# Row order of the bf16 q/k stacks in an attention and mixture-of-experts kernel: depth first and part second, in place of part first

## The chip, the cores and the metric

One Trainium2 chip, one core of it. The metric is the device time of one execution of the whole program, in microseconds (us); lower is better.

## The reference, cut to what matters

```python
x = x + attention(layernorm(x), ctx, ctx)      # x, ctx: (4, 512, 256) float32, 16 heads of depth 16
#   q = layernorm(x) @ Wq + bq ; k = v = ctx @ Wq + bq      (one projection for all three)
#   scores = q . k / 4 ; attn = softmax(scores) ; out = (attn @ v) @ Wo + bo
x = x + ffn(layernorm(x))
#   router: softmax over 8 experts, top 2 kept
#   expert: silu((x @ w1 + b1) * (x @ w3 + b3)) @ w2 + b2, inner width 352
#   plus one shared expert of the same form, on every token
```

Only the attention is touched by the change. Batches are independent there: 4 batches of 512 query and 512 context tokens.

## The kernel before, in words

Scores are needed to about float32 precision, but are computed by bf16 matmuls. So each of q and k is split into three bf16 parts whose sum is the float32 value: part 0 is the rounded value, part 1 the rounded rest, part 2 the rest of that. A product q.k is then approximated by the seven part pairs (0,0), (0,1), (0,2), (1,0), (1,1), (1,2), (2,0). With a depth of 16 the seven pairs make 7 x 16 = 112 rows (`SR`), which are laid on the partitions as one contraction: this is a **stack**. For each group `g` of 4 heads there is one stack of q and one of k (`q_st`, `k_st`, both in the tile `arena`), 2048 columns (4 heads x 512 tokens) of bf16 wide, so a row is 4 KB.

The work runs in these stages.

1. **Projection**, for each batch `b`: TensorE (PE) transposes tokens and context and multiplies by Wq, ScalarE (ACT) copies out (`k_evac` at L629, `q_evac` at L635), and VectorE (DVE) and GpSimd (POOL) make the parts (`project`, L842 to L859; `split`, L540 and L542). SyncE (SP) writes the parts to two DRAM scratch tensors, `q_parts` and `k_parts`, laid out (batch, part and group, depth, columns). That is `parts_out(b)`, L391, two transfers of 768 KB. The part buffers are two deep, so batch 3's parts may only be written when batch 1's have left (`dve.wait_ge(s_kd[b % 2], ...)` before L842).
2. **Stacks**: `stacks(b, g)` reads a group's rows back from DRAM into the stacks, with six transfers. Four of them fill 48 rows, 192 KB each (L399: one q part, three times over; L401: the three k parts); two fill the last 16 rows, 64 KB each (L403, L404). Together they are 896 KB. All six count up one semaphore, `s_st[g]`.
3. **Attention steps**, 16 in number: i = 4b + g. In step i PE computes for its group the scores (S2, L1394, contraction over 112 rows plus 2 rows that carry the negated row maximum), ACT takes their exponentials (L658), and PE multiplies them with v (L1341). In between PE computes the scores of the next but one unit a first time, transposed, only to find maxima (S1, L1317); DVE reduces them (L874, `nmax`). PE and DVE share a ring of 4 PSUM banks for S1. When a group's 16 maxima tiles are there, they are transposed (L1324) and copied to `mT` (L889).
4. **`mrow`**: SP moves `mT` into the two extra rows of the q stack, by two transfers of 4 KB (L426, 16 pieces of 256 B each). PE waits for both before the first S2 matmul of the step (`pe.wait_ge(s_mrow[g], 32 * (b + 1))`).
5. After attention: router, scatter of the tokens to blocks, 39 expert blocks (L1508, L1525), shared expert and output. Expert weights are loaded when attention's last read of `arena` is over.

Steps with g = 1 from batch 1 on also hold the output projection (L1330) of the batch before, those with g = 2 and g = 3 its next layer norm (L773, L811, on DVE).

**Order on the queue.** Every transfer named above is issued by SP, in program order: `parts_out(0)`, then, once both have landed, `stacks(0, 0)`, `stacks(0, 1)`, `parts_out(1)`, `stacks(0, 2)`, `stacks(0, 3)`, `parts_out(2)`, `parts_out(3)`; then a wait until all eight part transfers have landed; then `mrow` for steps 0 and 1. After that, in step i:

```python
mrow(b if g < NG - 1 else b + 1, (g + 1) % NG, ...)   # waits for mT of step i + 1
sp.wait_ge(s_s2, GH * TB * (i + 1))                   # all S2 matmuls of step i are done
stacks(b + 1, g)                                      # refills the stack of step i
```

so `stacks` is issued at the end of a step's S2 and the next `mrow` some way into the following step, behind it. The last four steps (batch 3) refill nothing.

The transfers as the built program carries them (step and count of each dimension, in elements of bf16):

```
L399  arena [46080, 48] [1, 1] [1, 2048]  <-  q_parts [0, 3] [2048, 16] [1, 2048]
L401  arena [46080, 48] [1, 1] [1, 2048]  <-  k_parts [131072, 3] [2048, 16] [1, 2048]
L403, L404  arena [46080, 16] [1, 2048]   <-  [2048, 16] [1, 2048]
L391  k_parts [512, 128] [65536, 6] [1, 512]  <-  128 partitions x 6 x 512
L426  arena [46080, 1] [128, 16] [1, 128] <-  mT [128, 16] [1, 1] [1, 128]
```

Of the kernel before, what the change touches and what calls it, by code (L numbers as in the profile page):

```python
# [18 lines left out]
def xattn_moe_kernel(nc, x, ctx_in, wq, bq, wo, bo, gate_wt, gate_b, w1, b1, w3, b3, w2, b2,  # L19
# [10 lines left out]
    B, S, D = x.shape  # L30
# [3 lines left out]
    DK = 16  # L34
    H = D // DK
    GH = 4
    NG = H // GH
# [18 lines left out]
    q_dram = nc.dram_tensor("q_parts", (B, 3 * NG, DK, GH * S), BF16).ap()  # L56
    k_dram = nc.dram_tensor("k_parts", (B, 3 * NG, DK, GH * S), BF16).ap()
# [3 lines left out]
    with ExitStack() as stack:  # L61
# [3 lines left out]
        def sem(name):  # L65
            return stack.enter_context(nc.semaphore(name))
# [35 lines left out]
        q_st = arena[:, 0:QK_N].bitcast(BF16).rearrange("p (g h s) -> p g h s", g=NG, h=GH)  # L102
        k_st = arena[:, QK_N:2 * QK_N].bitcast(BF16).rearrange("p (g h s) -> p g h s", g=NG, h=GH)
# [128 lines left out]
        s_st = [sem(f"s_st{g}") for g in range(NG)]  # L232
# [64 lines left out]
        SR = 7 * DK  # L297
# [51 lines left out]
        def _(sp):  # L349
# [17 lines left out]
            for g in range(NG):  # L367
                for j in range(GH):
                    h = GH * g + j
# [23 lines left out]

            def stacks(b, g):

                qd, kd = (dram[b].rearrange("(t g) d s -> g t d s", g=NG)[g] for dram in (q_dram, k_dram))
                for part in range(2):
                    rows = slice(3 * DK * part, 3 * DK * (part + 1))
                    sp.dma_start(q_st[rows, g, :, :].rearrange("p h s -> p (h s)"),  # L399
                                 qd[part:part + 1].to_broadcast([3, DK, GH * S])).then_inc(s_st[g], 16)  # L400
                    sp.dma_start(k_st[rows, g, :, :].rearrange("p h s -> p (h s)"), kd).then_inc(s_st[g], 16)  # L401
                rows = slice(6 * DK, 7 * DK)
                sp.dma_start(q_st[rows, g, :, :].rearrange("p h s -> p (h s)"), qd[2]).then_inc(s_st[g], 16)  # L403
                sp.dma_start(k_st[rows, g, :, :].rearrange("p h s -> p (h s)"), kd[0]).then_inc(s_st[g], 16)  # L404

            parts_out(0)
            load(2, 0, 1)
# [4 lines left out]
            for g in range(NG):  # L412
                stacks(0, g)
                if g == 1:
                    parts_out(1)
# [15 lines left out]
            def steps(b):  # L431
                last = isinstance(b, int) and b == B - 1
                offs, _ = batch_units(b)
                for g in range(NG):
                    i = NG * b + g
                    if not (last and g == NG - 1):
                        mrow(b if g < NG - 1 else b + 1, (g + 1) % NG,
                             ring_base(b) + offs[g] + step_units(g, *kinds(b, g)).index(("m", 0)))
                    if not last:
                        sp.wait_ge(s_s2, GH * TB * (i + 1))  # L440
                        stacks(b + 1, g)
# [1151 lines left out]
```

## Time and profile before

| | |
|---|---|
| runs | 611.25, 610.25, 603.41 us |
| median | 610.25 us |
| profiled execution, span from first to last instruction | 610.3 us |
| TensorE busy, share of the span | 522.4 us, 86% |
| VectorE busy | 392.9 us, 64% |
| mean granted TensorE clock | 0.923 |
| DMA, mean over the span | 101 GB/s |

The page of the profile gives the span alone as the profiled execution's own time. It equals the median within 0.1 us, so nothing lies around it that needs to be counted. Attention's steps run from 99.9 us to about 329 us; before that lie the projections and the first stacks, behind it the router and the experts.

### The profile page before, as it was taken

The page shows a single profiled execution, that of the slowest core. Times are in us where ns is not written, and L with a number is a line of the kernel's source. Part 1 is how long each engine was busy: PE and PEld are TensorE (multiplying, and loading weights), DVE is VectorE, ACT ScalarE, POOL GpSimd, SP SyncE. Part 2 cuts the span into 40 slices and gives each one's busy share as a digit, 9 for nine tenths or more (in the row PEclk, how much of TensorE's full clock was granted, in tenths as well). Part 3 has the DMA queues.
Part 4 walks back from the last instruction along what each step waited for, and adds up shares of the span by engine and source line. Part 5 has one row for each costly group of instructions (what it writes and reads, how often), then busy time and mean ns, then how long its engine had stood idle before and what let it go on. Part 6 is the DMA issues. An engine that isn't in the chain of part 4 may idle for free.

```text
span 610.3 us, 9502 instructions
## 1 busy us (share of the span) xinstructions
PE 522.4 (86%) x2297; PEld 270.5 (44%) x2298; DVE 392.9 (64%) x881; ACT 229.9 (38%) x477; POOL 112.6 (18%) x125
## 2 busy tenths in 40 slices
PE   5779376989899899898999698699999999999952
PEld 2444111222242223222345275367777777776521
DVE  6995796878789888995654836344444444443454
ACT  2333103756556555674653213123333233332220
POOL 1143450000000010010100277200000000000774
PEclk9889756989899999997999978799999999999977
DMA  7564261121122211210003995212121121110454
GB/s 241 141 199 166 87 223 50 47 76 60 62 64 68 80 54 63 75 61 25 2 1 107 392 371 191 77 45 65 64 60 60 60 69 60 60 61 34 128 156 129
DMA packets 47227, 61.59 MB, mean 101 GB/s; under 512 B 6905, under 2 KB 41570, under 8 KB 47202
## 3 DMA queue, kind: packets, MB, share of 16 engines
q1 hardware_dynamic: 44130, 52.90, 26.2%
q0 software_dynamic: 3072, 8.39, 4.3%
q8 instruction: 12, 0.20, 0.1%
q14 instruction: 13, 0.11, 0.1%
HBM read 41.48 MB, written 19.66 MB: 100 GB/s over the span
## 4 chain that ended last, share of the span: by engine, by line
PE 51%; DMA 13%; DVE 12%; SPq 8%; POOL 8%; issue 6%; ACT 2%; DVEq 0%; ACTq 0%; POOLq 0%
PE ps L1508 15%; PE ps L1525 8%; DMA arena<-mT 7%; PE ps L1341 7%; PE ps L1394 7%; POOL slot_rows L587 5%; PE ps L1317 5%; SPq L391 3%; POOL work L598 2%; PE ps L1517 2%; PE ps L1330 2%; DMA work<-block_results,place 2%; DVE nmax L874 2%; SPq L399 2%; DMA q_parts<-arena 2%
## 5 line engine op out<-in xcount | busy, mean ns | idle before, releaser
L874 DVE TENSOR_REDUCE nmax<-ps 128x1 f32<-128x512 f32 x256 | 162.1, 673 | 36.0 <-PE ps L1317 35.0
L658 ACT ACTIVATE arena<-ps 128x512 f32<-128x512 f32 x256 | 136.4, 599 | 125.3 <-PE ps L1394 124.1
L1394 PE MATMUL ps<-arena 114*128 114x512 bf16 x256 | 99.4, 398 | 21.1 <-DMA arena<-mT 17.2
L1317 PE MATMUL ps<-arena 112*128 112x512 bf16 x256 | 105.0, 417 | 12.0 <-DVE nmax L874 8.1
L1508 PE MATMUL ps<-arena,work 128*128 x312 | 107.4, 468 | 0.5 <-ACT work L722 0.5
L1394 PEld LDWEIGHTS ps<-arena 114*128 114x128 bf16 x256 | 25.2, 100 | 101.9 <-ACT arena L658 45.4
L1341 PE MATMUL ps<-arena 128*32 128x512 f32 x512 | 70.0, 619 | 0.5 <-DVE tA L896 0.5
L1508 PEld LDWEIGHTS ps<-arena,work 128*128 128x128 f32 x312 | 55.8, 193 | 22.7 <-issue 4.8
L598 POOL DMA_INDIRECT work<-block_results,place x32 | 30.3, 947 | 188.2 <-DMA block_results<-work 178.7
L1525 PE MATMUL ps<-arena,work 128*128 (+1 forms) x234 | 57.1, 379 | 0.7 <-ACT work L735 0.7
L1196 DVE TENSOR_TENSOR work<-ps,arena 128x352 f32<-128x352 f32 x39 | 20.5, 525 | 47.2 <-PE ps L1508 47.2
L1525 PEld LDWEIGHTS ps<-arena,work 128*128 128x128 f32 (+1 forms) x234 | 44.5, 190 | 13.1 <-issue 1.0
L728 ACT ACTIVATE work<-work 128x352 f32<-128x352 f32 x39 | 19.4, 497 | 76.1 <-DVE work L1200 76.1
L1317 PEld LDWEIGHTS ps<-arena 112*128 112x128 bf16 x256 | 25.7, 101 | 45.5 <-DVE nmax L874 23.0
L1194 DVE TENSOR_TENSOR work<-ps,arena 128x352 f32<-128x352 f32 x39 | 20.5, 525 | 36.2 <-PE ps L1508 35.6
L553 POOL COPY arena<-arena 128x256 f32<-128x256 f32 x16 | 11.0, 693 | 172.1 <-PE ps L1341 172.1
L1444 PE MATMUL ps<-work,sw_sb 128*128 128x512 f32 (+1 forms) x96 | 42.5, 595 | 0.0
L587 POOL DMA_INDIRECT slot_rows<-xn,slot x32 | 31.0, 968 | 24.4 <-DVE slot L1100 14.9
L1455 PE MATMUL ps<-sw_sb,work 128*128 128x256 f32 (+1 forms) x96 | 26.7, 444 | 9.4 <-ACT work L693 7.1
L733 ACT ACTIVATE work<-ps 128x256 f32<-128x256 f32 x39 | 15.0, 384 | 40.9 <-PE ps L1517 40.9
L685 ACT ACTIVATE work<-ps,sb_sb 128x512 f32<-128x512 f32 (+1 forms) x12 | 8.2, 686 | 53.8 <-PE ps L1444 53.8
L1455 PEld LDWEIGHTS ps<-sw_sb,work 128*128 128x128 f32 (+1 forms) x96 | 21.6, 229 | 15.3 <-ACT work L693 8.0
(153 smaller groups left out, 535.3 us busy)
## 6 DMA issues: line engine op xcount, KB each, us to landing
arena<-q_parts SPq DMA_DIRECT2D x32, 192.0 KB
arena<-k_parts SPq DMA_DIRECT2D x32, 192.0 KB
arena<-in_L_ffn_w SPq DMA_DIRECT2D x16, 352.0 KB
work<-slot_rows SPq DMA_DIRECT2D x39, 128.0 KB, 2.0
block_results<-work SPq DMA_DIRECT2D x39, 128.0 KB, 1.7
arena<-in_L_ffn_b SPq DMA_DIRECT2D x2, 1408.0 KB
xres<-in_x SPq DMA_DIRECT2D x4, 512.0 KB, 6.9
work<-in_ctx SPq DMA_DIRECT2D x4, 512.0 KB, 6.7
```

Of the source, the lines that this page charges most:

```text
L587: pool.indirect_dma_start(out=xs_dram, out_offset=bass.IndirectOffsetOnAxis(ap=slot[:, k, j:j + 1], axis=0), in_=xn[:, j, :], in_offset=No ...
L598: pool.indirect_dma_start(out=gath[:, j % 4, k, :], out_offset=None, in_=os_dram, in_offset=bass.IndirectOffsetOnAxis(ap=place[:, k, j:j + ...
L658: act.activation(probs[:, GH * (t % 2) + j, :], ps[:, BS2 + S2_BANK[n], :], ACT.Exp).then_inc(s_exp, 1)
L874: dve.tensor_reduce(nmax[:, par, u:u + 1], ps[:, BR + bank, :], AX_X, ALU.max, negate=True).then_inc(s_rc, 1)
L1194: dve.tensor_tensor(e_a[:, :], ps[:, 1 + 2 * par, 0:F], b13_sb[:, ex, 0:F], ALU.add).then_inc(s_dve, 1)
L1317: pe.matmul(ps[:, BR + bank, :], q_st[0:SR, slot_, j, P * c:P * c + P], k_st[0:SR, slot_, j, :], start=True, stop=True).then_inc(s_rp, 1)
L1341: ins = pe.matmul(ps[32 * j:32 * j + 32, BPV, :], v_grp[:, g % 2, t, j, :], probs[:, 4 * (t % 2) + j, :], start=(t == 0), stop=(t == TB - 1))
L1394: pe.matmul(ps[:, BS2 + S2_BANK[n], :], k_st[0:SR + 2, g, j, P * t:P * t + P], q_st[0:SR + 2, g, j, :], start=True, stop=True).then_inc(s_ ...
L1444: ins = pe.matmul(ps[0:rows, 2 * (n % 2) + half, :], sw13_sb[:, k, F * half + P * c:F * half + P * c + rows], x2T[:, b, k, :], start=(k == ...
L1455: ins = pe.matmul(ps[:, 6 + j // 2, D * (j % 2):D * (j % 2) + D], sh_hT[0:rows, c, P * j:P * j + P], sw2_sb[0:rows, c, :], start=(c == 0), ...
L1508: ins = pe.matmul(ps[:, 1 + 2 * par + half, 0:F], xbT[:, par, k, :], w13_sb[:, ex, k, F * half:F * half + F], start=(k == 0), stop=(k == K ...
L1525: ins = pe.matmul(ps[:, 6 + par, 0:D], e_hT[0:rows, par, c, :], w2_sb[0:rows, ex, c, :], start=(c == 0), stop=(c == FC - 1))
```

## The change: the order of the rows within a stack

Within each block of 48 rows, the rows stood part by part: 16 depths of one pair, 16 of the next, 16 of the third. Now they stand depth by depth: for each depth its three pairs. The same permutation is made in q and in k, so each row of the q stack still meets its own row of the k stack, and the sum over 112 rows has the same terms in another order. The last 16 rows and the two extra rows stay. No instruction is added, removed or moved on any engine; sizes, semaphores and waits are the same. What differs is the source side of L399 and L401 (L400 and L402 afterwards).

```diff
-                qd, kd = (dram[b].rearrange("(t g) d s -> g t d s", g=NG)[g] for dram in (q_dram, k_dram))
+                qd, kd = (dram[b].rearrange("(t g) d s -> g d t s", g=NG)[g] for dram in (q_dram, k_dram))
+                q_rows, k_rows = (st[0:SR, g, :, :].rearrange("p h s -> p (h s)") for st in (q_st, k_st))
                 for part in range(2):
                     rows = slice(3 * DK * part, 3 * DK * (part + 1))
-                    sp.dma_start(q_st[rows, g, :, :].rearrange("p h s -> p (h s)"),
-                                 qd[part:part + 1].to_broadcast([3, DK, GH * S])).then_inc(s_st[g], 16)
-                    sp.dma_start(k_st[rows, g, :, :].rearrange("p h s -> p (h s)"), kd).then_inc(s_st[g], 16)
-                rows = slice(6 * DK, 7 * DK)
-                sp.dma_start(q_st[rows, g, :, :].rearrange("p h s -> p (h s)"), qd[2]).then_inc(s_st[g], 16)
-                sp.dma_start(k_st[rows, g, :, :].rearrange("p h s -> p (h s)"), kd[0]).then_inc(s_st[g], 16)
+                    sp.dma_start(q_rows[rows, :],
+                                 qd[:, part:part + 1, :].to_broadcast([DK, 3, GH * S])).then_inc(s_st[g], 16)
+                    sp.dma_start(k_rows[rows, :], kd).then_inc(s_st[g], 16)
+                sp.dma_start(q_rows[6 * DK:SR, :], qd[:, 2, :]).then_inc(s_st[g], 16)
+                sp.dma_start(k_rows[6 * DK:SR, :], kd[:, 0, :]).then_inc(s_st[g], 16)
```

In the built program the sources become

```
L400  arena [46080, 48] [1, 1] [1, 2048]  <-  q_parts [2048, 16] [0, 3] [1, 2048]
L402  arena [46080, 48] [1, 1] [1, 2048]  <-  k_parts [2048, 16] [131072, 3] [1, 2048]
```

## Rows read from the trace of the kernel before

**Rows 1.** The page: busy times, GB/s in 40 slices of 15.3 us, shares of the chain

```profile
PE 522.4 (86%) x2297; PEld 270.5 (44%) x2298; DVE 392.9 (64%) x881; ACT 229.9 (38%) x477; POOL 112.6 (18%) x125
...
GB/s 241 141 199 166 87 223 50 47 76 60 62 64 68 80 54 63 75 61 25 2 1 107 392 371 191 77 45 65 64 60 60 60 69 60 60 61 34 128 156 129
...
PE 51%; DMA 13%; DVE 12%; SPq 8%; POOL 8%; issue 6%; ACT 2%; DVEq 0%; ACTq 0%; POOLq 0%
```

**Rows 2.** Chain of waits, 86 to 127 us: start, duration, what

```profile
86.86 10.40 DMA q_parts<-arena
...
98.08 1.71 DMA arena<-mT
...
117.81 8.51 DMA arena<-mT
```

**Rows 3.** Waits: who waited for whom, us in total, times, longest

```profile
PE ps L1394 <- DMA arena<-mT: 17.2, 7, 5.4
```

**Rows 4.** Timeline of PE: start, duration, line, operation, [idle before <- releaser]

```profile
99.88 0.58 PE L1394 MATMUL ps<-arena 114*128 114x512 bf16 x1 [5.43 <-DMA arena<-mT]
...
126.37 0.39 PE L1394 MATMUL ps<-arena 114*128 114x512 bf16 x1 [2.08 <-DMA arena<-mT]
...
196.26 0.39 PE L1394 MATMUL ps<-arena 114*128 114x512 bf16 x1 [0.50 <-DMA arena<-mT]
...
254.18 0.39 PE L1394 MATMUL ps<-arena 114*128 114x512 bf16 x1 [1.86 <-DMA arena<-mT]
...
281.19 0.61 PE L1394 MATMUL ps<-arena 114*128 114x512 bf16 x1 [2.85 <-DMA arena<-mT]
```

**Rows 5.** Windows from one step's last S2 matmul to the next's; last window begins step 13

```profile
core 0: us, PE busy (x) PEld busy (x) DVE busy (x) ACT busy (x) POOL busy (x), PEclk, DMA share, GB/s
111.15:123.11 11.96, 11.81 (x66) 3.36 (x65) 10.82 (x22) 8.46 (x17) 1.25 (x2) 1.00 0.21 67
123.11:138.84 15.73, 13.51 (x66) 3.62 (x65) 11.37 (x22) 8.69 (x17) 1.25 (x2) 0.89 0.20 69
150.80:166.75 15.95, 13.67 (x70) 3.88 (x72) 11.47 (x23) 8.95 (x18) 1.25 (x2) 0.89 0.20 68
194.50:207.32 12.82, 12.13 (x66) 3.55 (x65) 12.82 (x37) 8.48 (x17) 1.25 (x2) 1.00 0.22 68
207.32:223.33 16.01, 13.65 (x70) 3.62 (x73) 12.27 (x25) 8.50 (x17) 1.25 (x2) 0.89 0.19 65
251.07:265.24 14.17, 12.12 (x66) 3.54 (x65) 12.97 (x37) 8.47 (x17) 1.25 (x2) 1.00 0.21 72
281.19:292.00 10.81, 10.78 (x41) 4.15 (x41) 6.84 (x15) 4.56 (x8) 1.25 (x2) 0.71 0.00 1
```

**Rows 6.** Timeline of SP's queue, 111 to 124 us: start, duration of issuing

```profile
111.15 0.79 SPq L399 DMA_DIRECT2D arena<-q_parts  x1
...
114.98 0.41 SPq L404 DMA_DIRECT2D arena<-k_parts  x1
117.19 1.21 SPq L426 DMA_DIRECT2D arena<-mT  x2
123.11 0.80 SPq L399 DMA_DIRECT2D arena<-q_parts  x1
```

**Rows 7.** Timeline of SP's queue in the first stacks

```profile
51.22 6.88 SPq L391 DMA_DIRECT2D q_parts<-arena  x1
```

**Rows 8.** Timelines of ACT, PE and DVE around the last projection

```profile
60.84 1.27 ACT L629 ACTIVATE work<-ps,bq_sb 128x512 f32<-128x512 f32 x2 [4.55 <-POOL work L542]
63.31 1.04 PE L1297 MATMUL ps<-ident,work 128*128 128x128 f32 x8
66.04 0.69 DVE L842 CAST arena<-work 128x1024 bf16<-128x1024 f32 x1 [4.23 <-DMA k_parts<-arena]
66.65 1.28 DVE L845 COPY arena<-ps 128x512 f32<-128x512 f32 x2
86.51 9.66 DVE L874 TENSOR_REDUCE nmax<-ps 128x1 f32<-128x512 f32 x16 [0.33 <-PE ps L1317]
```

**Rows 9.** Windows: one with many part transfers, one of step 0's start

```profile
88.00:90.00 2.00, 1.95 (x5) 0.30 (x3) 2.00 (x4) 0.00 (x0) 0.00 (x0) 0.65 0.83 293
99.90:103.00 3.10, 3.10 (x8) 1.12 (x9) 1.83 (x4) 1.79 (x3) 0.00 (x0) 0.50 0.00 0
```

## The prediction

> **What bounds the kernel now.** I read first the page's busy times and its chain. PE is busy 86% of the span, and the chain that ended last lies 51% on PE; but 13% of it, some 79 us, is DMA [rows 1]. So the question is which DMA, and whether the changed one. The chain in order of time answers: around the attention stage its long DMA pieces are `q_parts<-arena`, 10.40 us, and `arena<-mT`, 8.51 us at 117.81 [rows 2]. Neither is a stack transfer. But an `mT` transfer moves 4 KB, and the one at 98.08, with nothing beside it, landed in 1.71 us [rows 2]. What makes it five times as long is what it queues behind.
>
> SP's timeline shows that: six stack transfers are issued from 111.15 to 115.4, the two `mT` transfers at 117.19, and the next stack transfers only at 123.11 [rows 6]. The `mT` landing at 126.33 (117.81 + 8.51) is therefore 15.2 us behind the first stack issue. The third thing is the DMA column of the windows: in the step 111.15 to 123.11 the mean busy share of the 16 engines is 0.21, and 0.19 to 0.22 in all the other steps with stacks [rows 5]. 3 of 16 is 0.19. Three engines that work without a pause, and thirteen that stand idle, give just that. The four 48-row transfers hold 768 of the 896 KB and have a source whose outermost dimension counts 3. 256 KB on each of three engines in 15.2 us is 17 GB/s on each. The `mT` transfers are cut in 16 pieces over the engines; the pieces that fall on the three busy ones wait for all the stack rows ahead of them. This is the step of the argument that matters most, and the trace shows it by the share alone.
>
> A rule bears on this. The Trainium skill, page "DMA: Bandwidth & Descriptors", section "Why a DMA increments its semaphore by 16 and not by 1", says that a transfer is spread over the largest number of engines up to 16 that divides the slowest dimension, not counting ones, of both source and destination. By that rule, the trace agrees: 3 and 48 give 3 (0.19), and after the change 16 and 48 give 16.
>
> PE pays for it. It waits for `mT` seven times, 17.2 us in all [rows 3]: 5.43 before step 0, and six more times, of which 2.08, 0.50, 1.86 and 2.85 are shown [rows 4]; the two others, before steps 4 and 8, are the rest, 2.2 each. And after a wait of 2 us its granted clock falls to half (1.2 GHz in place of 2.4) for a while: in step 2 the mean is 0.89 of 15.73 us, so 3.5 us at half clock, which loses 1.7 [rows 5]. Wait and clock, 2.08 + 1.7 = 3.8, are exactly what step 2 (15.73) takes over step 1 (11.96), which has the same work and no wait. That pair of rows is the best price in the trace.
>
> **The change part by part.** No instruction moves; six transfers stay six. What changes is the time from a stack's issue to its landing.
>
> *Issuing.* A 48-row transfer takes SP 0.7 to 0.8 us, a 16-row one, whose outermost count is 16 already, 0.41 [rows 6]. Between them lies what is to be expected; I take no change, 4.2 us for the six. Up to 0.4 us more for each of four would move the `mT` issue not at all, as 1.8 us lie between.
>
> *Draining.* Lower bound: 896 KB at 293 GB/s, the rate of the window in which part transfers keep 83% of the engines busy [rows 9], is 3.1 us, which hides behind the 4.2 us of issuing. Upper bound: 15.2, as now. By the present rate for one engine, 56 KB at 17 GB/s is 3.3 us. I take 5.5 us from first issue to last landing. In a step it hardly matters: `mT` must be in 2.1 us earlier (2.85 at the worst wait), so any drain below about 12 us removes all the waits. With 5.5, `mT` issued 6.0 us after the first stack finds empty queues and lands in about 2 us, at 119 to 120, where PE wants it at 124.3.
>
> *Steps, at PE.* The prices by step:
> - step 2: 15.73 becomes 11.96, 3.8 saved. Step 4: 15.95 becomes 11.96, 4.0 saved [rows 5]. DVE was busy 11.4 us in each, just below 11.96, so it does not bind.
> - step 7: the 0.50 wait saves nothing, as DVE is busy 12.82 of 12.82 us [rows 5].
> - step 8: 16.01. PE would need 11.96, but DVE comes in late from step 7 and was busy 12.27. I take 12.3, 3.7 saved.
> - step 11: 14.17 with a wait of 1.86, DVE busy 12.97 [rows 4, 5]. 1.2 saved.
> - step 13: the wait of 2.85, and behind it 10.81 us at a mean clock of 0.71, so 6.3 us at half, 3.1 lost [rows 4, 5]. Maxima work is still in this step, but DVE is busy only 6.84. 5.9 saved.
>
> The sum is 3.8 + 4.0 + 0 + 3.7 + 1.2 + 5.9 = 18.6 us.
>
> *Before the steps.* Here the stacks hold up two more things. First, the transfers of the parts of batch 1 queue behind two groups of stacks; SP itself stands 6.88 us at issuing one of them [rows 7]. DVE waits 4.23 us for the landing of k's, at 66.04, since it may not overwrite the buffer [rows 8]. What is late next: ACT has batch 3's k ready at 60.84 + 1.27 = 62.1, so the cast could go 3.9 earlier; but the copy of v behind it (L845) needs PE's transposes, which end at 64.35, so its two copies end at about 65.0, not 67.93. That is 2.9 saved for everything behind on DVE. Second, the `mT` transfers of step 0 stand on SP behind a wait until all parts have landed, which is at 97.26 [rows 2]; PE is done with its maxima work 5.43 us before step 0 begins [rows 4]. With short queues the last parts are issued at about 72 and land by 80; DVE's first maxima are ready at about 83, so `mT` lands near 86, while PE works on the second group's scores until 91.5. The wait goes whole: 5.4 saved. Together 8.3 us, and step 0 starts at about 91.5.
>
> Is that given back in step 0? DVE's second group of maxima ends at 96.17 [rows 8], so 93.3 afterwards, behind PE's start. Its 16 maxima of step 0 take 0.6 us each, so it ends at some 104; PE, 11.3 us after 91.5, at 102.8, some two units ahead, which the ring of four allows. PE starts at half clock now, 0.50 [rows 9]; it may start at full clock then, or not. I count 0, with plus or minus 1.5 for it.
>
> Behind attention all shifts as it is: stacks are over, and expert weights wait for attention's end.
>
> Sum: 18.6 + 8.3 = 26.9. 610.3 - 26.9 = 583.4 us. The median of the runs is 610.25, so it is the same there; I say 583. As the three runs reach from 603.4 to 611.3, I allow 7 us downward for that alone.
>
> **The rivals.**
>
> *A, DVE takes over.* In steps 5 to 8 DVE is busy nearly as long as PE would need without waits, and in steps 7 and 11 it fills the step [rows 5]. If the ring of four banks does not even this out, each step of batches 0 to 2 takes DVE's 12.8 rather than 11.96, and the gain of steps 2, 4 and 8 falls by 0.9 each, and step 11's goes; with another 3 us lost at the start of the steps, where DVE runs late, the gain is 26.9 - 2.7 - 1.2 - 3 = 20, so 590 us. For it: DVE at 12.82 of 12.82. Against it: steps 1 and 2 with 10.8 and 11.4.
>
> *B, only the steps gain.* The parts still land late, because now their own 16 engines all hold stack rows before them, where thirteen were free. In the 58 us from the first stack issue to step 0 the slices of the page read 87 to 223 GB/s, which is 9 MB in all [rows 1]; at its mean of 155 GB/s this fills the time. Then 8.3 turns into 0 to 3: 26.9 - 6.8, again 590 us. Against it: 293 GB/s are reached beside working engines [rows 9].
>
> *C, the change doesn't spread the rows.* If the number of engines is not set by the outermost count but for instance by the destination or by the part, all stays: 610, or 603 at the low run. Against it are the 16-row transfers' short issue and the 0.19 to 0.22 share, which the destination's 48 rows would not give.
>
> *D, slower.* Sixteen engines read one 4 KB row three times over in a row, and the rows of all of them lie side by side in 64 KB of DRAM. If these reads hold one another up, all 16 engines, not three, are blocked for `mT`. Each engine has 14 rows in a step (12 and 2), and now 66, at 0.24 us each. The point from which it decides is 15.2 / 14 = 1.1 us a row, 4.6 times as long as now. At 6 times, a step's stacks drain in 20 us, longer than a step; twelve steps would take 20 in place of 13 to 14 on average, some 70 us more: 680 us. No row speaks for it.
>
> **How the numbers follow.** The forecast, 583 (577 to 588 by its own terms): 0.63. A or B, about 590: 0.25. C, no change: 0.06. D or another loss: 0.02. The remaining 0.04 is a larger gain than summed, by the clock at step 0 and in the projections, under 575. The range goes from 575 to 596: the low side takes the 7 us of the fast run among the three, the high side A and B together in part. Two per cent, about what a measurement of this kernel can tell from no change, is 12 us, so faster begins below 598. Faster: 0.63 + 0.25 + 0.04 less 0.02 for A and B together, 0.90. Same: 0.08. Slower: 0.02.
>
> **What the profile of the changed kernel would show.** The DMA share in the first six microseconds of a stack's issue stands at 0.4 to 0.8 and near 0 in the rest of the step, with about the same 67 GB/s over the step. The landing of `mT` is about 2 us everywhere, and PE's waits for it are gone, but for small ones. Steps 2 and 4 take 12.0 us, and the granted clock is 1.00 in them. DVE's wait for `k_parts<-arena` is gone, and step 0 starts at 91 to 92. SP's 6.88 us at L391 shrinks below 1. The forecast is wrong if the share stays at 0.19 (C), if steps 2 and 4 take 12.8 with DVE full (A), or if step 0 starts after 95 (B).

## The result, and the profile after

| | before | after |
|---|---|---|
| median of the runs | 609.0 us (603.41 to 611.25, 4 runs) | 586.2 us (584.52 to 588.08, 4 runs) |
| span of the profiled execution | 610.3 us | 585.7 us |
| TensorE busy, share of the span | 86% | 89% |
| mean granted TensorE clock | 0.923 | 0.931 |
| ratio after / before | | 0.9672, 95% interval 0.9631 to 0.9712 |

The profiled execution of the changed kernel had a time of its own of 587.67 us, 2.0 more than its span. In every later execution of either kernel the time lies 2.0 us above the span too. If it did so in the profiled execution before, that one took 612.3 us, above the highest of the four runs of before, and the front page's remark that nothing lies around the span does not hold; this matters below.

The page after. The chain's DMA share fell from 13% to 5%, where [rows 1] stood; before step 0, the rates in slices 3 to 5 are higher (209, 252 and 209 GB/s where there were 199, 166 and 87), and in slice 6 it is over (84 in place of 223):

```profile
PE 518.4 (89%) x2297; PEld 269.6 (46%) x2298; DVE 392.8 (67%) x881; ACT 229.1 (39%) x477; POOL 112.8 (19%) x125
...
GB/s 246 152 209 252 209 84 2 76 107 73 65 64 65 63 64 81 89 21 2 1 29 376 364 249 150 39 61 63 63 63 63 63 63 59 66 50 31 144 155 132
...
PE 57%; DVE 16%; POOL 9%; issue 7%; DMA 5%; ACT 3%; SPq 1%; DVEq 0%; POOLq 0%; ACTq 0%
```

The windows by step, which answer to [rows 5] (same cut, from one refill's issue to the next; the first is step 0 from its first matmul; the last two are the halves of step 1). Behind PEclk stand the busy share of the 16 DMA engines and GB/s:

```profile
91.64:103.12 11.48, 11.20 (x50) 3.50 (x48) 10.87 (x22) 8.13 (x15) 0.00 (x0) 0.86 0.01 3
103.12:115.08 11.96, 11.81 (x66) 3.35 (x65) 10.83 (x22) 8.47 (x17) 1.26 (x2) 1.00 0.31 78
115.08:127.05 11.97, 11.82 (x66) 3.36 (x65) 11.10 (x22) 8.47 (x17) 1.25 (x2) 1.00 0.33 79
139.01:151.06 12.05, 11.96 (x70) 3.47 (x71) 11.17 (x23) 8.62 (x18) 1.26 (x2) 1.00 0.34 78
178.82:191.82 13.00, 12.26 (x66) 3.48 (x65) 13.00 (x37) 8.47 (x17) 1.25 (x2) 1.00 0.27 73
191.82:203.92 12.10, 12.02 (x70) 3.49 (x73) 12.10 (x25) 8.50 (x17) 1.25 (x2) 1.00 0.31 77
231.65:244.66 13.01, 12.27 (x66) 3.49 (x65) 13.01 (x37) 8.47 (x17) 1.25 (x2) 1.00 0.28 71
103.12:109.10 5.98, 5.98 (x34) 1.72 (x33) 5.11 (x12) 4.16 (x9) 0.64 (x1) 1.00 0.61 153
109.10:115.08 5.98, 5.83 (x33) 1.63 (x32) 5.72 (x12) 4.31 (x9) 0.62 (x1) 1.00 0.01 3
```

Two things stand out. A refill is now a burst: 0.61 of the engines' time in the first half of a step, 0.01 in the second, where it was 0.2 without end. And steps 2, 4 and 8 take 11.97, 12.05 and 12.10 us in place of 15.73, 15.95 and 16.01, at full granted clock.

SP's timeline, as in [rows 6] and [rows 7]:

```profile
48.83 0.54 SPq L391 DMA_DIRECT2D q_parts<-arena  x1
...
103.12 0.59 SPq L400 DMA_DIRECT2D arena<-q_parts  x1
...
106.29 0.41 SPq L404 DMA_DIRECT2D arena<-k_parts  x1
109.16 1.18 SPq L426 DMA_DIRECT2D arena<-mT  x2
115.08 0.59 SPq L400 DMA_DIRECT2D arena<-q_parts  x1
```

The timelines of DVE and PE around the start, as in [rows 8] and [rows 4]. DVE no longer waits for a DMA at L842, and PE begins step 0 with no idle time before it:

```profile
61.86 0.69 DVE L842 CAST arena<-work 128x1024 bf16<-128x1024 f32 x1 [0.33 <-ACT work L629]
63.67 1.29 DVE L845 COPY arena<-ps 128x512 f32<-128x512 f32 x2 [1.12 <-PE ps L1297]
...
91.64 0.63 PE L1394 MATMUL ps<-arena 114*128 114x512 bf16 x1
```

No wait of PE for a DMA stands in the attention steps any more.

### The profile page after: what moved, and what is told of

Read it like the earlier page. It is cut to its first block, busy times and chain, and to the rows that moved or that the text cites. A ratio compares the mean times of both kernels' runs of the same rounds, so it can differ in the third digit from the quotient of the medians.

```text
span 585.7 us, 9502 instructions
## 1 busy us (share of the span) xinstructions
PE 518.4 (89%) x2297; PEld 269.6 (46%) x2298; DVE 392.8 (67%) x881; ACT 229.1 (39%) x477; POOL 112.8 (19%) x125
## 4 chain that ended last, share of the span: by engine, by line
PE 57%; DVE 16%; POOL 9%; issue 7%; DMA 5%; ACT 3%; SPq 1%; DVEq 0%; POOLq 0%; ACTq 0%
PE ps L1508 16%; PE ps L1341 9%; PE ps L1525 8%; PE ps L1394 8%; DVE nmax L874 5%; PE ps L1317 5%; POOL slot_rows L587 5%; POOL work L598 4%; PE ps L1517 2%; ACT arena L658 2%; PE ps L1330 2%; DMA xres<-in_x 2%; PE ps L1499 2%; PE ps L1274 2%; DMA work<-block_results,place 1%
## 5 line engine op out<-in xcount | busy, mean ns | idle before, releaser
L1317 PE MATMUL ps<-arena 112*128 112x512 bf16 x256 | 102.9, 409 | 8.4 <-DVE nmax L874 7.4
L1394 PE MATMUL ps<-arena 114*128 114x512 bf16 x256 | 97.1, 390 | 3.7 <-ACT arena L658 2.5
L553 POOL COPY arena<-arena 128x256 f32<-128x256 f32 x16 | 11.1, 694 | 147.2 <-PE ps L1341 147.2
```

Source lines behind the costliest of these rows:

```text
L1317: pe.matmul(ps[:, BR + bank, :], q_st[0:SR, slot_, j, P * c:P * c + P], k_st[0:SR, slot_, j, :], start=True, stop=True).then_inc(s_rp, 1)
L1394: pe.matmul(ps[:, BS2 + S2_BANK[n], :], k_st[0:SR + 2, g, j, P * t:P * t + P], q_st[0:SR + 2, g, j, :], start=True, stop=True).then_inc(s_ ...
```

## The experiments

Eleven runs were made: seven further kernels, and the kernel before, the changed kernel (twice) and e1 once more. Since two of the terms below come from single traces, here first all traces cut at the same places (us): start of step 0 at PE; from there to the first refill's issue; from the issue of the first to that of the last of the 12 refills, which is steps 1 to 11; from there to the first load of expert weights; the rest; the span.

| kernel | step 0 starts | step 0 | 12 refills | steps 12 to 15, router | rest | span |
|---|---|---|---|---|---|---|
| before | 99.88 | 11.27 | 154.09 | 64.03 | 281.0 | 610.3 |
| before, second trace | 100.33 | 11.78 | 147.54 | 62.78 | 281.6 | 604.0 |
| after | 91.64 | 11.48 | 141.54 | 60.25 | 280.8 | 585.7 |
| after, second trace | 91.66 | 11.82 | 141.58 | 58.15 | 280.6 | 583.8 |
| after, third trace | 91.69 | 11.87 | 141.55 | 58.15 | 280.9 | 584.2 |
| e1, half of the transfers | 88.87 | 11.48 | 141.54 | 60.96 | 282.0 | 584.9 |
| e1 again | 88.90 | 11.49 | 141.57 | 58.16 | 281.4 | 581.5 |
| e2, 16 rows each | 92.85 | 11.87 | 141.54 | 58.15 | 280.7 | 585.1 |
| e3, first filling only | 89.16 | 12.08 | 152.32 | 61.65 | 281.7 | 596.9 |
| e4, refills only | 102.42 | 11.29 | 141.54 | 59.40 | 281.5 | 596.2 |
| e5, mT from GpSimd | 94.67 | 12.03 | 149.42 | 60.82 | 283.3 | 600.2 |
| e9, eight engines | 91.09 | 11.48 | 141.56 | 60.98 | 281.5 | 586.6 |
| e8, after and mT from GpSimd | 90.35 | 11.55 | 141.51 | 63.76 | 283.4 | 590.6 |

Wherever the refills are spread, they take 141.5 us, to 0.1 us, in nine traces of six kernels: there PE (and DVE in the g = 3 steps) sets the pace and no DMA.

A second measure serves below: the trace's semaphore events tell when the last increment of a refill arrives. Counted from the refill's first issue, that is 13.7 to 15.7 us in the kernel before, 6.7 to 7.1 in the changed kernel, 10.3 to 10.9 in e1, 8.6 to 9.6 in e2 and 9.9 to 11.1 in e9.

**Is it a matter of how many rows are spread?**

```diff
 for part in range(2):
-    sp.dma_start(q_rows[rows, :], qd[:, part:part + 1, :].to_broadcast([DK, 3, GH * S]))...
-    sp.dma_start(k_rows[rows, :], kd)...
+    if part == 0:   # as the changed kernel
+        ...
+    else:           # as the kernel before: "g t d s" and to_broadcast([3, DK, GH * S])
+        ...
```

> The first 48 rows of each stack depth first (source outermost count 16), the second 48 part first (count 3). Theory (queueing: mT waits only while the three engines are still draining stack rows): the backlog on each of the three engines halves, drained about 7.6 us after the first stack issue, well before the 12 to 13 us at which PE wants mT. All waits for mT are gone, steps 2 and 4 take 12.0 us, step 0 starts within 2 us of the changed kernel's 91.6. Whole: ratio to before 0.965 to 0.972, about 587 to 591 us. Rival (the gain goes with the share of rows that are spread): half the gain, ratio 0.983, about 599 us, with waits of about 1 us left in steps 2 and 4.

Measured: 585.6 us median against 607.9, ratio 0.963 (0.958 to 0.968). Once more, beside the changed kernel on one chip, below. The steps with refills are as in the changed kernel; DVE waited 1.1 us for `k_parts<-arena`. The rival falls: half the backlog is as good as none. The time is not proportional to it; only what comes later than PE wants it counts. Two expectations missed without harm: a refill landed after 10.3 to 10.9 us, not 7.6, and step 0 began at 88.9 us, 2.8 before the changed kernel's, where 2 were allowed. With the second goes a difference of the clock: from 42 to 50 us, in the projections, PE's granted clock was 1.00 in both traces of e1, and 0.79, 0.62 and 0.60 in the three of the changed kernel.

**Is it the order of the rows, or the spread?**

```diff
-for part in range(2): ... 48 rows, source outermost count 3 ...   # the kernel before
+for n, (qt, kt) in enumerate(((0, 0), (0, 1), (0, 2), (1, 0), (1, 1), (1, 2), (2, 0))):
+    sp.dma_start(q_rows[DK * n:DK * (n + 1), :], qd[qt]).then_inc(s_st[g], 16)
+    sp.dma_start(k_rows[DK * n:DK * (n + 1), :], kd[kt]).then_inc(s_st[g], 16)
```

> Rows part first as in the kernel before, but each 48-row transfer cut into three of 16 rows (outermost count 16 on both sides), 14 transfers of 64 KB a stack in place of 6. Theory (only the spread over engines matters, not the order of rows): the same waits vanish, step 2 takes 12.0 us, ratio 0.965 to 0.972; SP issues for 14 x 0.41 = 5.7 us instead of 3.7, which just fits ahead of the mT issue. Rival (the row order matters, or the reading of one row three times by one engine): as the kernel before, 1.00, or a busy share of the DMA engines that differs clearly from the changed kernel's 0.31 to 0.34 a step.

Measured: 586.8 us, ratio 0.965 (0.960 to 0.970). Rows stand part first as in the kernel before, and the gain is whole. In its second window the DMA share is the changed kernel's too:

```profile
116.68:128.64 11.96, 11.81 (x66) 3.36 (x65) 11.08 (x22) 8.46 (x17) 1.25 (x2) 1.00 0.31 79
```

So the order of rows is only the means. The expected 5.7 us of issuing were not quite met: it was 7.7 us, from 116.68 to 124.4, which put `mT`'s issue 1.7 us later in that step than in the changed kernel, and it was still in time.

**How many engines does an outermost count give?**

```diff
+for o in range(0, DK, 8):          # 24 rows, source outermost count 8
+    sp.dma_start(q_rows[rows, :], qd[o:o + 8, part:part + 1, :].to_broadcast([8, 3, GH * S])).then_inc(s_st[g], 16)
+    sp.dma_start(k_rows[rows, :], kd[o:o + 8]).then_inc(s_st[g], 16)
```

> Depth first, each 48-row transfer cut into two of 24 rows with a source outermost count of 8. Theory (the outermost count is the number of engines): during the drain the mean busy share is at most 0.5 of the sixteen, against 0.19 with a count of 3 and up to 0.95 with 16; each of the eight holds 24 rows, drained within 7 us of the first issue; no waits for mT, steps as in the changed kernel. Rival (the row order alone makes the spread): a share over 0.6 somewhere in the drain.

Measured: 588.63 us in one execution, steps as in the changed kernel. Windows of its drain, in which only 24-row transfers run:

```profile
117.00:120.00 3.00, 3.00 (x18) 0.84 (x17) 2.87 (x8) 2.18 (x5) 0.63 (x1) 1.00 0.40 134
120.00:121.00 1.00, 1.00 (x8) 0.26 (x9) 1.00 (x3) 1.00 (x3) 0.00 (x0) 1.00 0.38 139
```

0.40 lies under the 0.5 of eight engines. The changed kernel in the drain of the same refill:

```profile
117.00:118.50 1.50, 1.50 (x11) 0.45 (x11) 1.50 (x4) 1.50 (x4) 0.00 (x0) 1.00 1.03 229
118.50:120.00 1.50, 1.50 (x13) 0.35 (x6) 1.37 (x4) 0.72 (x2) 0.63 (x1) 1.00 0.91 240
```

In the microsecond behind the two windows of e9 the share was 0.69, above the rival's bound of 0.6; but there the two 16-row transfers and `mT` run, which are on all engines. So the share speaks for the theory, but is no clean test.

The semaphore events are one. Each of the twelve refills left 96 landing increments in the changed kernel, 16 for each of its six transfers. It left 48 in the kernel before and 104 in e9. Take off 16 for each of the two 16-row transfers, and 4 are left for each transfer with a source count of 3, and 9 for each with a count of 8: the count and one more. That one more comes early: in the first refill of the kernel before these are the four at 112.35, 113.16, 113.90 and 114.65 us, each some 1.1 to 1.2 us behind an issue. Of the other 44, the first 26 have come by 117.19 us, 13 for each 16-row transfer, and the last 18, three for each of the six transfers, come from 117.20 to 125.78. `mT` shows the same three engines: of the 32 increments of its two transfers in step 1, 26 had come by 119.58 us, and the last six came from 125.00 to 126.33.

The rule that the prediction took from the Trainium skill, page "DMA: Bandwidth & Descriptors", section "Why a DMA increments its semaphore by 16 and not by 1", gives 3, 8 and 16 engines for the three kernels; by that rule, the trace agrees. The expectation that e9's refills drain within 7 us was missed (9.9 to 11.1 to the last increment); PE never waited for them.

**Which part of the gain comes from where?** e3 calls the new `stacks` for batch 0 only, e4 for the refills only:

```diff
-                stacks(0, g)
+                stacks_depth(0, g)      # e3
-                        stacks(b + 1, g)
+                        stacks_depth(b + 1, g)      # e4
```

> Depth first only in the first filling of the four stacks (batch 0), part first in all the refills during the steps. Theory: only the part before step 0 gains: step 0 starts at 91.6 as in the changed kernel, steps 2, 4 and 8 keep 15.7 to 16.0 us. 8 us less than before: ratio 0.987, about 601 us. Rival (DVE and PE make up for the late start during the steps, so that the early part is worth nothing by itself): 1.00. Second rival (the start is worth more, since the backlog at the start also sets the phase of the later waits): 0.98 or less.

Measured: 599.0 us, ratio 0.981 (0.974 to 0.988).

> Depth first only in the refills during the steps, part first in the first filling. Theory: step 0 starts at 99.9 as before, steps 2, 4, 8 take 12.0 to 12.1 us, step 13 has no wait: 16 to 18 us less than before, ratio 0.971 to 0.975, about 593 us. The gains of e3_first and this one sum to that of the changed kernel. Rival (DVE binds once waits are gone): steps of 12.8 us and a ratio of 0.98 or more.

Measured: 597.0 us, ratio 0.981 (0.976 to 0.986). The waits that are left, e3 first, then e4 (who waited for whom, us in total, times, longest):

```profile
PE ps L1406 <- DMA arena<-mT: 10.4, 8, 2.5
```

```profile
DVE arena L854 <- DMA k_parts<-arena: 8.6, 1, 8.6
PE ps L1406 <- DMA arena<-mT: 5.4, 1, 5.4
```

Each half does what was said: e3 starts step 0 early, at 89.2 (2.5 before the changed kernel, again with the clock at 1.00 from 42 to 50 us), and keeps the waits in the steps; e4 has no waits in the steps (141.54) and starts at 102.4. The two gains, 1.9% and 1.9%, sum to 3.8%, within the uncertainty of the 3.3% and 3.5% that were measured for the whole. Each is clear of no change; whether it reaches 2% is open. Of the expected sizes, e3's 8 us (ratio 0.987) lies just within the interval, and the medians differ by 8.9; the second rival, a start that is worth more, is neither shown nor excluded. e4's 16 to 18 us is too much: the interval ends at 0.976, and the medians differ by 10.9. Its rival, DVE that binds at 12.8 us a step, is not the cause, since its steps take 141.54 us like those of the changed kernel. The table has the reason: the kernel before, cut at the same place, takes 154.09 us in one trace and 147.54 in another.

**Is before's trace typical?**

> The kernel before once more, for a second trace. Theory: waits for mT again, 11 to 18 us in the steps and before step 0, but spread otherwise over the steps when the start is shifted; the time from first to last refill 148 to 156 us, against 141.5 without waits. This makes the 603 to 612 us of the runs before. Rival (each wait stands where it stood): steps 2, 4, 8 at 15.7 to 16.0 again, and the spread of the runs comes from elsewhere.

Measured: 605.98 us, in one execution; 147.54 us from the first refill to the last, just under the 148 to 156 expected. The rival falls. From PE's timeline in this second trace of the same code, six of its ten waits:

```profile
100.33 0.59 PE L1394 MATMUL ps<-arena 114*128 114x512 bf16 x1 [5.19 <-DMA arena<-mT]
126.62 0.39 PE L1394 MATMUL ps<-arena 114*128 114x512 bf16 x1 [1.37 <-DMA arena<-mT]
139.34 0.39 PE L1394 MATMUL ps<-arena 114*128 114x512 bf16 x1 [0.69 <-DMA arena<-mT]
152.42 0.39 PE L1394 MATMUL ps<-arena 114*128 114x512 bf16 x1 [1.04 <-DMA arena<-mT]
165.05 0.39 PE L1394 MATMUL ps<-arena 114*128 114x512 bf16 x1 [0.67 <-DMA arena<-mT]
193.33 0.39 PE L1394 MATMUL ps<-arena 114*128 114x512 bf16 x1 [0.23 <-DMA arena<-mT]
```

and its steps 2 and 3:

```profile
124.07:137.47 13.40, 11.88 (x66) 3.36 (x65) 11.08 (x22) 8.47 (x17) 1.26 (x2) 1.00 0.23 75
137.47:150.19 12.72, 11.88 (x66) 3.36 (x65) 11.07 (x23) 8.47 (x17) 1.26 (x2) 1.00 0.21 72
```

Here each of these steps waits a little (1.37, 0.69, 1.04, 0.67) and the granted clock stays 1.00. In the first trace steps 2, 4 and 8 waited 2.1 to 2.3 us, and each lost another 1.7 us to half clock. The work of the three DMA engines is the same; what differs is in which portions PE waits for it. In these two traces half clock followed the waits of 2.08, 2.19, 2.27 and 2.85 us in the steps, and none of the others, of which the longest was 1.86. It isn't as clean elsewhere: in e3 and e5 half clock also followed a wait of 1.87 and one of 1.88 us.

**Does mT wait in the queue, or at the engines?**

```diff
-                        mrow(...)        # SP, behind stacks on its queue
+            for i in range(2, NG * B):   # GpSimd
+                v_group(i // NG, i % NG)
+                scale(i - 2)
+                mrow_next(i - 1)         # pool.wait_ge(s_rc, ...), two pool.dma_start of mT
```

> The stacks as in the kernel before (part first, source outermost count 3); only the mT transfers are issued by GpSimd on its own queue, after scale of the step, and no longer by SP, so they neither stand behind the stack rows on SP's queue nor behind SP's wait for the parts. Theory (what hurt was standing behind stack rows in one queue, not the three engines being busy): mT lands 2 to 4 us after issue, no wait of PE for mT, steps 2 and 4 take 12.0 us; the engines' busy share stays 0.19 to 0.21. DVE's wait for k_parts of 4 us or more stays, PE starts step 0 when its maxima work is done, at 94 to 98. Ratio 0.968 to 0.975, about 590 us. Rival (pieces on the three busy engines are slow whatever queue they come from, as the engine works off all it was given in order): waits as before, ratio 1.00.

Measured: 602.1 us against 606.9, ratio 0.992 (0.989 to 0.995). Neither outcome that was named. From the traces: first the landing of `mT` (min/median/max), in the kernel before and in e5, then the waits in e5, then a piece of its chain:

```profile
DMA to landing us min/median/max: 1.7/2.3/9.2
DMA to landing us min/median/max: 1.6/2.1/5.0
```

```profile
PE ps L1397 <- DMA arena<-k_parts: 7.2, 6, 1.9
DVE arena L845 <- DMA k_parts<-arena: 7.2, 1, 7.2
PEld ps L1397 <- DMA arena<-mT: 0.8, 1, 0.8
```

```profile
131.64 0.74 SPq L399
...
135.19 12.04 DMA arena<-k_parts
147.36 0.61 PE ps L1397
```

Of the theory, the part on the queue holds in the main: the longest landing of `mT` is 5.0 us in place of 9.2, although the DMA share of e5's steps is 0.20 to 0.23 as before. (The medians say nothing here. The two transfers of a step count up one semaphore, and the profile gives the first 16 increments to the first of them, which so reads short in either kernel.) Behind a refill the second transfer of a step lands in 4.2 to 5.0 us, where 2 to 4 was expected, and in 1.6 when no refill is under way. So the busy engines still cost it some 3 us. By the Trainium skill, page "DMA: Bandwidth & Descriptors", section "Queues, rings and completion order", each engine holds a ring of its own for each queue and takes turns between them; by that rule, the trace agrees. But the waits don't go. PE now waits at the same place for the stack itself: refill issued from 131.64, landed at 147.2, 15.6 us later, and the step that needs it begins 13.8 us after the issue. The steps cost 149.4 us, between the two traces of the kernel before. In the kernel before both waits end nearly together, since `mT` is the next thing behind the stack in the queue, and the chain names only the last: before each of the six steps of its first trace in which PE waited, the stack's last increment came 0.3 to 0.6 us ahead of `mT`'s. What is gained here is the start: PE begins step 0 at 94.7, 5.2 to 5.7 us earlier, since `mT` no longer stands behind SP's wait for the parts. Some of it is lost again behind attention: the column "rest" reads 283.3 us in e5 and 283.4 in e8, the two kernels that issue `mT` from GpSimd, and 280.6 to 282.0 in all others. Why is not shown.

**Can the changed kernel be improved on?** The changed kernel, e1 and the changed kernel with e5's edit (e8), on one chip beside one another:

> The changed kernel, timed beside e11_half_timed and e8_both on one chip, to see whether one of those two beats it. Theory: 0.963 to 0.970; steps with refills 141.5 us in all again, since PE sets them; the runs differ only by where PE's clock falls before step 0 and behind the last refill.

> Half of the 48-row transfers depth first, once more. Theory: the same as the changed kernel within 0.3%, since in both the stacks and mT land before PE wants them. Rival (fewer engines on the stack rows leave the parts and mT a free way): 0.3% to 0.8% faster than the changed kernel.

> The changed kernel with the mT transfers issued by GpSimd on its own queue as well. Theory: with refills landed 5 to 6 us after their issue nothing stands ahead of mT on either queue, and step 0 already begins when PE has done its maxima work: no difference from the changed kernel, within 0.3%; 141.5 us from first to last refill. Rival (a queue of its own for mT is worth something by itself): 0.5% or more faster.

Measured: 585.0, 585.1 and 588.6 us against 606.5; ratios 0.965 (0.959 to 0.970), 0.965 (0.960 to 0.970) and 0.968 (0.963 to 0.974). No version beats the changed kernel. e8 was expected within 0.3% of it and came out 0.6% slower by the medians, with intervals that overlap; its refills took the same 141.5 us, and its trace loses time behind them (63.76 us) and in the rest. The second trace of the changed kernel had this expectation:

> The changed kernel once more, for a second trace. Theory: all steps with refills as in the first trace to 0.1 us (141.5 us from the first refill issue to the last); what differs is where PE's clock falls in the projections and behind the last refill. If the clock fall behind step 13 belongs to the change, it stands here too, and the time from the last refill issue to the first expert weight issue is 60.3 us; if it is chance, that time is 58 to 61 and step 0 starts between 88.5 and 92.

It gave 585.83 us in one execution: refills 141.58, step 0 at 91.66, and 58.15 in place of 60.25 behind the last refill. So the loss behind step 13, told below, isn't in every execution.

## Why the prediction was right, and where its sizes were off

Forecast 583 us, range 575 to 596, faster by over 2%: measured 586.2 us and a ratio of 0.967. The direction and the range held, and so did the cause, too few DMA engines on the stack rows; of PE's waits behind it the prediction saw only one of two. By its steps:

1. **Three engines, then sixteen.** Right: shares of 0.19, at most 0.40, and about 1 for counts of 3, 8 and 16, and 3, 8 and 16 landing increments beside the early one; e2 shows that the row order itself does nothing. The prediction rested this on the share alone; `mT`'s increments in the trace of before, 26 early and 6 late, say it more directly.
2. **Issuing and draining.** The six transfers were expected to cost SP 4.2 us as before; they cost 3.6 (103.12 to 106.70). From first issue to last landing 5.5 us were expected; it is 6.7 to 7.1, although the engines are done sooner: the share is 0.61 over the first 6.0 us of the step and 0.01 behind. The 1.2 to 1.6 us cost nothing, since PE wants the stack later.
3. **What PE waits for.** Incomplete. The prediction followed the chain to `mT` alone. The stack that `mT` queued behind was itself due at the same moment, since PE waits for both before the first S2 matmul of a step. In the trace of before it landed 0.3 to 0.6 us ahead of `mT`. e5 shows it by taking `mT` out of the queue, which leaves 7.2 us of PE's waits, now for the stacks. The forecast didn't suffer, since the spread speeds up both; that is luck as much as judgement. The same reasoning would have promised e5 some 24 us (18.6 and 5.4); it gained 4.8 (0.8% of 606.9). The statement that any drain under 12 us would do is borne out by e1 and e9, whose refills landed after 9.9 to 11.1 us and kept no wait, not measured to its edge.
4. **The steps.** Against the first trace of before each price was met: step 2 saved 3.8 (3.8 said), step 4 3.9 (4.0), step 7 lost 0.2 (0), step 8 saved 3.9 (3.7), step 11 1.2 (1.2). Together 12.5 us. Step 13: from the last refill's issue to the first router transposes of that stage (L1358) 41.7 us became 35.9, so 5.9 saved, as said. Then 2.1 of them were lost again. PE's clock was 1.00 in this stretch before; after, in the windows 282 to 286 and 286 to 290 us, it is

```profile
282.00:286.00 4.00, 3.25 (x26) 1.94 (x24) 0.50 (x1) 2.02 (x4) 0.00 (x0) 0.99 0.00 0
286.00:290.00 4.00, 4.00 (x19) 2.53 (x22) 1.38 (x2) 1.29 (x3) 0.00 (x0) 0.58 0.00 0
```

   The two other traces of the changed kernel have 58.15 us for the whole stretch where this one has 60.25, and so have e2 and one trace of e1. What decides whether the clock falls there is open.
5. **The start.** Said 91.5 for step 0; it is 91.64, and 91.66 and 91.69 in the others. DVE's copies of v end at 64.96 (65.0 said). The wait for parts is gone. The rival B, parts still late behind stack rows on all engines, is out: the parts' transfers of batch 1 were issued at 48.4 and 48.8 us and nobody waited. That it fits to 0.2 us is in part luck. The sum carried over the projections' times from the trace of before, with the clock that they had there (0.60 from 42 to 50 us), and in the changed kernel the clock fell there too. With the same first filling and the clock at 1.00 in this stretch, e3 started at 89.2. The old filling started at 99.9, 100.3 and, in e4, where DVE waited 8.6 us for the parts, 102.4. So the 8.3 said lies at the low end of what the traces show, 8.2 to 13.3.
6. **The size.** 26.9 us was forecast. Span for span it was 24.6: the 12.5, 5.9 less 2.1, 8.0 up to the first refill and 0.2 elsewhere. By the medians it is 22.8, by the ratio 20. The term that was mis-sized is the steps' 18.6, which was priced from one trace, and an unlucky one: in the second trace of before the same 12 refills take 6.5 us less, and 6.0 us, not 12.5, are there to be saved. The assumption that nothing lies around the span was wrong too, by 2.0 us. It hid that the profiled execution took 612.3 us, if it was like all others in this, and so was longer than the median by 2.0 us.
7. **The rivals.** A, DVE takes over: only where it already had, 13.00 and 13.01 us in steps 7 and 11 with DVE busy throughout; steps 2 and 4 are at 12.0. C is excluded. D, sixteen engines hold one another up: in a weak form. An engine's busy time for one step's rows rose from 0.21 x 16 x 11.96 = 40 to 0.31 x 16 x 11.96 = 59 engine-microseconds, so 1.5 times per row; D needed 4.6.

## What to carry to other kernels

Look at the DMA engines' mean busy share during a transfer, not at its GB/s: here a flat 3/16 through a whole stage was three engines that never rested, and the outermost dimension of the source told which transfers they were. Where semaphore events are at hand, the increments that a transfer leaves tell how many engines it ran on. Behind such a backlog, ask what else is due at the same moment: the chain names only the wait that ended last, and taking that one out of the queue may uncover the next. A wait whose phase shifts from run to run should be priced from two traces, since the same backlog cost 6 us in one and 12.5 in the other.

## What was not expected of the hardware

- The same 896 KB took 1.5 times the engines' time when sixteen worked instead of three (59 against 40 engine-microseconds a step). e2, in which no row is read three times over by one transfer, has the same 0.31, so that is not the reason; which it is stays open.
- Issuing became cheaper with the count of 16: 0.56 to 0.64 us for a 48-row transfer in a refill, where it was 0.70 to 0.82. With a count of 8 and 24 rows it was 0.67 to 0.78.
- What the kernels without waits still differ by goes with where PE's clock falls, before step 0 and in the router stage. The stretch behind the last refill took 58.15 us in four traces, whose clock is 1.00 there up to 300 us, and 59.4 to 63.8 in five others, in which a window of 4 to 10 us behind 284 us has a clock of 0.50 to 0.68. In none of the nine does PE wait for a refill.
